# Spectral convolution with group norm: the order of weight maxima, plane copies and output copies, and a spectrum load in parts of 48 and 16 rows

**Profiler page.** The page is one execution under the profiler, slowest core; times in us unless marked ns, Lnnn a source line. Parts: engine busy times, 40 slices in busy tenths (PEclk is TensorE's granted clock), DMA queues, the critical chain, the costliest instruction groups (busy, mean ns, idle before and its releaser), DMA issues.

```text
span 3164.8 us, 74714 instructions
## 1 busy us (share of the span) xinstructions
PE 2393.8 (76%) x31616; PEld 2313.4 (73%) x31616; DVE 1623.4 (51%) x2389; ACT 1124.3 (36%) x1249; POOL 323.9 (10%) x1273
## 2 busy tenths in 40 slices
PE   7999999999999445445344454440998988988989
PEld 7999999999999445445344444340997977977978
DVE  5555555555553243443443443430675766766767
ACT  3444444444444233332332332320332322322323
POOL 2233323333332000000000000000000000000000
PEclk9999999999999767767766767665999999999999
DMA  6667666766679967777667777652699999999998
GB/s 192 188 211 221 192 191 209 220 191 190 219 210 201 271 216 257 274 271 271 226 220 270 273 270 266 217 220 96 220 386 341 371 343 351 355 347 363 333 345 318
DMA packets 386827, 817.29 MB, mean 258 GB/s; under 512 B 9424, under 2 KB 140496, under 8 KB 370256
## 3 DMA queue, kind: packets, MB, share of 16 engines
q1 hardware_dynamic: 315808, 673.65, 64.3%
q10 hardware_dynamic: 66064, 70.29, 7.3%
q0 software_dynamic: 4608, 68.16, 5.1%
HBM read 541.53 MB, written 270.53 MB: 257 GB/s over the span
## 4 chain that ended last, share of the span: by engine, by line
PE 63%; DMA 16%; DVE 8%; issue 8%; SPq 2%; ACT 2%; ACTq 0%; DVEq 0%; POOL 0%; POOLq 0%
PE ps L950 16%; PE ps L861 15%; PE ps L874 14%; DMA g_spectrum<-arena 13%; PE ps L962 11%; DVE small L579 6%; PE ps L925 4%; DVE arena L603 2%; SPq L317 2%; ACT arena L807 2%; DMA arena<-f_spectrum 1%; PE ps L888 1%; PE ps L890 1%; DMA wring<-g_spectrum 1%; PE ps L889 0%
## 5 line engine op out<-in xcount | busy, mean ns | idle before, releaser
L925 PE MATMUL ps<-arena,wring 128*64 128x64 f32 x8320 | 505.5, 297 | 575.1 <-DVE small L579 496.3
L925 PEld LDWEIGHTS ps<-arena,wring 128*64 128x64 f32 x8320 | 499.8, 215 | 580.8 <-issue 580.8
L950 PE MATMUL ps<-tab,wring 128*64 128x128 f32 x8192 | 519.6, 280 | 163.8 <-DMA wring<-g_spectrum 95.9
L950 PEld LDWEIGHTS ps<-tab,wring 128*64 128x64 f32 x8192 | 455.1, 139 | 193.1 <-issue 167.3
L840 ACT ACTIVATE arena<-ps,small 128x1024 f16<-128x1024 f32 x256 | 285.3, 1114 | 750.4 <-PE ps L950 750.4
L861 PE MATMUL ps<-tab,wring 128*128 128x128 f32 x4096 | 540.0, 278 | 5.0 <-ACT wring L722 3.4
L677 DVE SCALAR_TENSOR_TENSOR arena<-ps,small,arena 128x1024 f16<-128x1024 f32 x256 | 328.6, 1284 | 393.0 <-ACT arena L840 393.0
L874 PE MATMUL ps<-tab,wring 128*128 128x130 f32 x4096 | 523.4, 276 | 0.0
L861 PEld LDWEIGHTS ps<-tab,wring 128*128 128x128 f32 x4096 | 497.3, 193 | 5.3 <-issue 5.3
L874 PEld LDWEIGHTS ps<-tab,wring 128*128 128x128 f32 x4096 | 491.0, 192 | 0.2
L554 DVE COPY wring<-ps 128x512 f32<-128x512 f32 x256 | 177.1, 692 | 471.0 <-PE ps L861 471.0
(11 more groups left out here) (37 smaller groups left out, 610.6 us busy)
## 6 DMA issues: line engine op xcount, KB each, us to landing
wring<-in_x_dram SPq DMA_DIRECT2D x128, 1024.0 KB, 14.4
out_dram<-wring SPq DMA_DIRECT2D x63, 2048.0 KB, 16.2
g_spectrum<-arena POOLq DMA_DIRECT2D x32, 2080.0 KB, 13.9
wring<-L_conv_weights_real_dram SPq DMA_DIRECT2D x15, 4160.0 KB, 39.8
wring<-L_conv_weights_imag_dram ACTq DMA_DIRECT2D x15, 4160.0 KB, 37.4
arena<-f_spectrum SPq DMA_DIRECT2D x30, 2080.0 KB, 13.6
wring<-g_spectrum SPq DMA_DIRECT2D x120, 520.0 KB, 12.5
f_spectrum<-arena SPq DMA_DIRECT2D x16, 2080.0 KB, 16.0
```

Of the source, the lines that this page charges most:

```text
L925: ins = nc.tensor.matmul(ps_g[(m * GPQ + n) % 4][CO * k:CO * k + CO, y - n * GK], w_sb[:, m // 2, :, (2 * s + k) * KY + y], planes[:, s::2 ...
L950: ins = nc.tensor.matmul(ps_v[n % 2][KH * r:KH * r + KH, b, :, o], g3[:, s, o, n * CB + b, r:r + KH], table.rearrange("p (h m) -> p h m", ...
```

**Timings so far.**

| | before |
|---|---|
| time, median of 3 runs | 3168.07 us (3166.72 to 3169.44) |
| profiled execution: time, span | 3166.5 us, 3164.8 us |
| first stage, to the start of mixing | 0 to 1068 us |
| mixing (first product to last) | 1068 to 2120 us |
| inverse stage, first product to the end | 2216 to 3165 us |
| share of the span busy: PE, DVE, ACT, POOL | 76%, 51%, 36%, 10% |
| granted clock of TensorE, 1100 to 1700 us | 0.70 |
| DMA share in the windows of 1100 to 2020 us | 0.71 to 0.77, at 244 to 264 GB/s |
| mean of one `weight_max` (L579), one output copy on VectorE (L617) | 2319 ns, 1664 ns |
| load of planes (L304), issue to landing, min/median/max | 9.2/13.6/23.0 us |
| mean granted clock of the whole profiled execution | 0.87 |

**Reference program.**

```python
def conv(x, weights_real, weights_imag, bias):
    x_freq = jnp.fft.rfft2(x, norm='ortho')
    x_seg = x_freq[:, :, :64, :].reshape(32, 64, 4, 16, 65)
    w = weights_real + 1j * weights_imag
    out_top = jnp.einsum('bihxy,hioxy->bohxy', x_seg, w).reshape(32, 64, 64, 65)
    out_freq = jnp.pad(out_top, ((0, 0), (0, 0), (0, 64), (0, 0)))
    return jnp.fft.irfft2(out_freq, s=(128, 128), norm='ortho') + bias

def group_norm(v, G=32, eps=1e-5):      # groups of 2 channels
    g = v.reshape(B, G, C // G, H, W)
    m, s = jnp.mean(g, axis=(2, 3, 4), keepdims=True), jnp.var(g, axis=(2, 3, 4), keepdims=True)
    return ((g - m) / jnp.sqrt(s + eps)).reshape(v.shape)

result = x + conv(group_norm(x), weights_real, weights_imag, bias)
```

**Change tried.** In each pair of mixing, VectorE does `weight_max` ahead of `build` in the same step, and its output copy (`copy_groups`) comes ahead of the last build instead of ahead of all. ScalarE does its four output copies in one go ahead of its last build, where before one went ahead of each build but the first. TensorE waits for the weight maxima only in odd pairs, the ones after which a weight slot is loaded anew. In the inverse stage the first spectrum is loaded in 48 and 16 rows instead of 62 and 2; the second part waits for the last store of mixing.

```diff
             sp.wait_ge(mix_done, NQ * GPQ)
-            load_g3(0, 0, slice(0, KX - 2))
+            load_g3(0, 0, slice(0, KX - 16))
             sp.wait_ge(g_stored, 16 * NQ)
-            load_g3(0, 0, slice(KX - 2, KX))
+            load_g3(0, 0, slice(KX - 16, KX))
             load_g3(1, 1)
...
             def mix_turn(i, m, first=False, last=False):      # VectorE
-                copy_groups(i, m, first)
                 for n in range(GPQ):
+                    if n < WP and not (first and m == 0):
+                        weight_max(i, m, n)
+                    if n == GPQ - 1:
+                        copy_groups(i, m, first)
                     if not (last and m == BODY2 - 1):
                         build(*((i, m + 1) if m + 1 < BODY2 else (i + 1, 0)), n)
-                    if n < WP and not (first and m == 0):
-                        weight_max(i, m, n)
...
             def mix_turn(i, m, head, x0, last):               # ScalarE
                 for n in range(GPQ):
-                    if n:
-                        copy_group(i, m, n)
+                    if n == GPQ - 1:
+                        for copied in range(1, GPQ):
+                            copy_group(i, m, copied)
                     if not (last and m == BODY2 - 1):
                         build(*((i, m + 1) if m + 1 < BODY2 else (i + 1, 0)), n)
...
                     else:                                     # TensorE, fifth group of a pair
                         pe.wait_ge(g_dve, (i * BODY2 + m + 1) * G_ACT)

-                        pe.wait_ge(w_seen, (i * BODY2 + m + 1) * WP)
+                        if s:
+                            pe.wait_ge(w_seen, (i * BODY2 + m + 1) * WP)
```

**Estimate beforehand.** The prediction took mixing to be bound by a ring of waits through the store, with no engine full. 31 pairs saving 4.8 us each (149) plus 78 at the border gave 227 off 3168: 2941 us, range 2900 to 3000.

**Outcome.** The kernel now needs 3.7% less time.

The changed kernel takes 3049.23 us (median, 3047.81 to 3051.11), the kernel before beside it 3167.39 us (3165.0 to 3169.44). The ratio is 0.9628 with a 95% interval of 0.9611 to 0.9644: 118 us are gone, 3.7%. Forecast were 227 us, so the direction held and the size was about twice too large; 3049 us lies above the stated range of 2900 to 3000.

What follows compares the result with a forecast made beforehand.

Steps and rivals of the forecast that it cites:

- The store leaves the chain: In mixing, the copy goes behind builds and maxima, which no longer wait for the previous pair's store (13.76 us).
- The load of planes takes its place: In mixing, pairs then wait for the planes loaded two pairs ahead; 14.5 us of work follow their landing.
- Their landing after even pairs: In mixing, planes come 16.5 us after an even pair's end, as before the change, making that pair time 31.0 us.
- Contention as a surcharge: In mixing, the DMA share rises from 0.71 to 0.77 to about 0.88, taken as 1 us for slower landings.
- The border: Between mixing and inverse stage, parts of 48 and 16 rows bring the first spectrum's second part 78 us earlier.
- Weights as the next limit: In mixing, more transfers at once slow stores, planes and weights until pairs wait for weights; slower had chance 0.02.
- the slower end: Whole kernel: pairs wait for weights, 48 and 16 rows move as slowly as 62; near 3185 us, chance 0.02.

**Why the prediction was right in direction and wrong in size.**

The change made the kernel 118 us faster, 3167.4 to 3049.2 us. Forecast were 227 us, to 2941 us. The measured gain has two causes. The new order in mixing took the wait for the store off VectorE's work, and the parts of 48 and 16 rows made the first load of the inverse stage fast. With the parts of 62 and 2 rows put back, and only the new order kept, the kernel took 3114.2 us, so the order is worth about 54 us by that run (45 us by the traces) and the parts about 65 (71 by the traces). The two do not act on each other: in that run mixing took 1007.1 us as in the changed kernel (1006.6), and TensorE's wait for the load 96.6 us as in the kernel before (95.9). The main cause of the shortfall is that the planes after even pairs stand in SyncE's queue behind the real weights: with just these loads moved to GpSimd's queue the kernel took 2875.1 us.

- *The store leaves the chain: right.* The forecast said that VectorE's output copy, put behind the maxima and builds, no longer makes them wait for the store of the pair before. The share of that store in the chain of waits fell from 47.4% to 8.8% (1400 to 1700 us).
- *The load of planes takes its place: right.* On the page of the kernel before it has 1% of the chain of the whole span, on the page of the changed kernel 13%, and 48.8% of the chain from 1400 to 1700 us. The work behind its landing was forecast at 14.5 us a pair and measured 14.5 us (1493.51 to 1508.02). After odd pairs the planes land in 10.4 us, as taken from the trace of before.
- *Their landing after even pairs: wrong, the step that failed.* The forecast took the 16.5 us of the kernel before as the duration of this load, with 1 us on every pair for more traffic. It was a remainder, not a duration.

  The load sits in one queue behind the real weights, which are issued after the odd pair ahead of it. In the kernel before the real weights were issued at 1525.0 us and the planes were used at 1573.8, 48.8 us later; after the change it was 1508.7 and 1558.0, 49.3 us. The landing is tied to the issue of the weights, so when the pair in between came to its end 8 us sooner, the planes were waited for 8 us longer: 24.4 us. Two pairs were forecast at 58 us and take 63.8; over 31 pairs that is 90 of the 104 us by which mixing stayed behind its forecast. Most of the rest is a base that was read too high: 33.8 us a pair for the kernel before, where the 31 pairs behind the first (1083.65 to 2119.89 us) make 33.4, some 12 us in all.

  Two runs show the cause. With half of the weights' bytes left out (one execution), the planes came 11.6 us after the pair's end and the kernel took 2860.7 us. With all bytes, but the planes after even pairs issued in GpSimd's queue ahead of the pair's store, they came after 12.1 us, two pairs took 54.3 us instead of 63.8, and mixing 837 us instead of 1007. How much of this comes from going ahead of the store was not tried apart.

  The Trainium skill, "DMA: Bandwidth & Descriptors", section "Queues, rings and completion order", says that on each DMA engine the entries of one queue are taken up in order and that the engine goes round between the queues packet by packet; the traces agree: SyncE's queue moved packets of 1 KB, weights, for at least 7 us after the planes had been issued in it, while the store in GpSimd's queue, issued 2 us after them, landed in 11.6 us.
- *Contention as a surcharge: wrong in kind.* The forecast raised the DMA share from 0.71 to 0.77 up to 0.88 and turned that into 1 us a pair. The measured share was 0.77 (1200 to 1800 us). Two pairs were 50 us of nearly full work (0.98) and 13 us of none, and what counts is what stands ahead in the full part. With the planes after even pairs in GpSimd's queue the share was 0.90; the planes after odd pairs then came after 13.2 us instead of 10.4, which is the clash the surcharge stood for.
- *The border: right in kind, 71 us where 78 were forecast.* 62 rows moved at 54 GB/s with a little over a tenth of the DMA engines busy (mean share), while with 60 rows the share was 97%. With parts of 48 and 16 rows TensorE's wait fell from 95.85 to 24.42 us. With parts of 60 and 4 rows the wait was 30.9 us and the time 3059.0 us, so the number of rows decides, and not whether 16 divides it or how early the large part starts. The Trainium skill, "DMA: Bandwidth & Descriptors", section "Why a DMA increments its semaphore by 16 and not by 1", gives the rule: a load is spread over the largest number of engines, at most 16, that divides the slowest dimension of both its source and its destination, which here is the rows. By that rule it is 2 engines for 62 rows, 15 for 60 and 16 for 48; the busy shares and the three waits agree. The missing 7 us are the last store: the forecast had it land 8 us after the last product (2128 against 2119.89), and it took 15.4 us (2088.44 against 2073.03), 13.05 of them from issue to landing. The second part behind it took 9 us, as forecast. The kernel before had that size already: its last store, issued at 2122.25, took 12.8 us.
- *Weights as the next limit: the slower end was not met.* In the changed kernel the weights land in 45 us in the median, and the pairs that need them begin later than that. The parts of 48 and 16 rows did not move as slowly as the 62 either.

Left open: how the 45 us of mixing gain are shared between VectorE's order, ScalarE's order and TensorE's dropped wait for maxima was not tried apart, so their single shares are not shown.

**What to carry to other kernels.**

A time from issue to landing is a duration only if nothing stands ahead in the same queue. Before it goes into a sum, look what was issued in that queue earlier and measure from there as well: if that distance is the constant one, shortening the work in between buys nothing. A small load that is waited for should not stand behind a large one that is not; move the small one, and leave the large ones each their queue. And for loads by rows choose numbers with a large divisor up to 16: 62 rows in place of 60 cost 55 us here.

**What the runs showed of the hardware that was not expected.**

In which engine's queue a load was issued was worth 6% of the whole time with the same bytes (3049.2 to 2875.1 us). The Trainium skill says of transfers begun on several engines ("DMA: Bandwidth & Descriptors", section "Issuing engines are not separate DMA queues") that this "will only save the time on the sequencer it takes to initiate the DMA"; here the measurements decide otherwise. The wait for planes fell from 24.4 to 12.1 us by a change of queue. And a single queue did not fill the DMA engines' bandwidth with these weights, which go in packets of about 1 KB. With both halves in ScalarE's queue and nothing else under way it moved 191 GB/s (1498 to 1508 us of that run; below is 1497 to 1511 us, with the end of the load in it). With a half each in SyncE's and ScalarE's queues the changed kernel moved 355 GB/s (1525 to 1535 us, nothing else under way).

```profile
DMA packets 2383, 2.47 MB, mean 176 GB/s; under 512 B 12, under 2 KB 2383, under 8 KB 2383
...
q10 hardware_dynamic: 2382, 2.47, 102.8%
```

The records show the DMA engines fully busy in both cases, so a full busy share of the DMA engines was no sign here that their bandwidth was used up.
